# A transformer block with linear attention and routed experts: slot loops written out, opening and small orders changed

### What is the reference?

```python
mod = (_silu(L0_c) @ L0_wmod).reshape(4, 6, 1, -1)
sa, ca, ga, sb, cb, gb = (mod[:, i] for i in range(6))
ga = (2 * (ga >= 0) - 1) * jnp.maximum(jnp.abs(ga), 0.25)   # gb likewise
h = _layernorm(x) * (1 + ca) + sa
# attention: q, k = elu(.) + 1; S += k v^T, z += k over the tokens; out = (S q) / max(z q, EPS)
x = x + ga * attention(h, w_qkv, w_out)
h = _layernorm(x) * (1 + cb) + sb
# experts: softmax of h @ w_router.T, top 2, places by cumulative count, those over capacity dropped
y = sum(combine[:, e:e+1] * (silu(h @ w_gate.T) @ w_down[e].T) for e in range(8))
return x + gb * y
```

### Which lines change?

The slots of ScalarE, VectorE, GpSimd and TensorE are all written out, and what each does early is spread over the first slots. In the opening the loads are split and reordered, the modulation's products come in slots -4 and -2, VectorE makes the first group's low parts, and the fill of the slot rows is issued by ScalarE in slot 3. For each group: the placing (`place_expert`, `place_token`) moves behind the first step of the division of the scaled sums, ScalarE's copy of the attention's columns goes ahead of the second transposed half, the products with the low parts come last in a projection's first block, and the rows are sent as four pairs spaced over the slots.

```diff
-        def run_slots(eng, slot, early=None, early_at=1):
-            for it in (-1, 0, 1):
...
-            with eng.Fori(2, TILES // 8 - 1) as it:
-                for j in range(8):
-                    slot(it, j, 24 + j)
...
+        def run_slots(slot, early=None):
+            for n in range(-8, TILES + 10):
+                slot(n // 8, n % 8, n)
+                if early and n < 8:
+                    early(n + 8)
...
@@ GpSimd, slot_
                 if leaving and gn != GROUPS:
                     send(2 * q)
-                if q == 0 and group_ok(gn + 1):
+                if leaving and q == 0 and gn != GROUPS:
+                    if tile_ok(n):
+                        pool.wait_ge(knt_full, T + 1)
+                    send(1)
+                if q == 0 and group_ok(gn + 1) and gn >= 0:
...
-                if leaving and gn != GROUPS:
-                    send(2 * q + 1)
+                if leaving and q == 1 and gn != GROUPS:
+                    send(3)
@@ ScalarE, opening
-            act.dma_start(wmod_sb, wmod).then_inc(c_in, 16)
-            act.wait_ge(wr_zero, 1)
-            for dst, src in ((w_qkv_raw, wqkv), (w_o[:], wo), (w_r[:, :, 0:E], wr), (w_g_raw, wg)):
-                act.dma_start(dst, src).then_inc(w_in, 16)
-            act.wait_ge(consts, N_CONST)
-            act.dma_start(xe[:, 0:D + 4].rearrange("(p n) r -> p n r", p=P),
...
+            act.dma_start(wmod_sb[:, :, 0:2 * D], wmod[:, :, 0:2 * D]).then_inc(wm_in[0], 16)
+            act.dma_start(w_qkv_raw, wqkv).then_inc(wq_in, 16)
...
+                if j == 11:
+                    act.wait_ge(consts, N_CONST)
+                    act.dma_start(xe[:, 0:D + 4].rearrange("(p n) r -> p n r", p=P),
...
@@ ScalarE, slot_
-                if stage1 and q == 0:
-                    stage1_transposed(it, G, 1, bcol)
-                    stage1_hi(G, 0)
                 if tile_ok(n - 1):
...
                     act.activation(ATs[:].rearrange("p c i -> p (c i)"), MA[:, 0:D], ACT.Copy).then_inc(at_done, 1)
                 if stage1 and q == 0:
+                    stage1_transposed(it, G, 1, bcol)
+                    stage1_hi(G, 0)
                     stage1_hi(G, 1)
@@ VectorE, early and slot_
+                if j == 4:
+                    for cidx in range(DC):
+                        dve.wait_ge(h_hi, cidx + 1)
+                        dve.tensor_tensor(hT[:, 1, cidx, :], hT_raw[:, cidx, :], hT[:, 0, cidx, :].bitcast(F32),
+                                          ALU.subtract).then_inc(h_lo, 1)
...
-                    place_ids(it, gp)
-                if tile_ok(n - 1):
-                    normalise_heads(T, between)
+                    if tile_ok(n - 1):
+                        normalise_heads(T, lambda: place_expert(gp), lambda: place_token(gp))
...
+                elif tile_ok(n - 1):
+                    normalise_heads(T, between, between)
+                if q == 0 and group_ok(gn + 2) and gn >= 1:
+                    ln1_stats(it, G, gp)
@@ TensorE, stage1_qk
-                    pe.wait_ge(h_lo, 2 * N + 2)
+                    pe.wait_ge(h_hi, 2 * N + 2)
...
-                for cc in range(DC):
-                    for i, (hp, wp) in enumerate(SPLIT):
+                for i, (hp, wp) in enumerate(SPLIT):
+                    if m == 0 and hp == 1:
+                        pe.wait_ge(h_lo, 2 * N + 2)
+                    for cc in range(DC):
```

More of the change, by code:

```diff
@@ L149, in adaln_block @@
         Smf = Sm[:].rearrange("p a h i -> p (a h i)")
-        mod12 = Smf[0:BATCH, DC * 6 * D:(DC * 6 + 4) * D].rearrange("p (k d) -> p k d", k=4)
-        tmp, sgn = (EX[0:BATCH, i, :].rearrange("p (k d) -> p k d", k=2) for i in range(2))
+        tmp, sgn = (KT[0:BATCH, 1, i, :].rearrange("p (k d) -> p k d", k=2) for i in range(2))
         wmod_sb = Smf[:, 0:DC * 6 * D].rearrange("p (a n) -> p a n", a=DC)
@@ L158, in adaln_block @@
         w_qkv_raw = Hf[:, 0:DC * 3 * D].rearrange("p (c n) -> p c n", c=DC)
+        mod12 = Hf[0:BATCH, 2048:2048 + 4 * D].rearrange("p (k d) -> p k d", k=4)
         w_g_raw = h2T[:]
@@ L193, in adaln_block @@
         w_in = sem("w_in")
+        wq_in = sem("wq_in")
+        wm_in = [sem("wm_in_sa_ca"), sem("wm_in_rest")]
         c_in = sem("c_in")
@@ L284, in at_least @@
                 eng.wait_ge(s, n)
-        def run_slots(eng, slot, early=None, early_at=1):
-            for it in (-1, 0, 1):
-                for j in range(8):
-                    slot(it, j, it * 8 + j)
-                    if early and it == -1 and j == early_at:
-                        early()
-            with eng.Fori(2, TILES // 8 - 1) as it:
-                for j in range(8):
-                    slot(it, j, 24 + j)
[L296 to L300, removed]
+        def run_slots(slot, early=None):
[3 more added lines that the diff above has]
+                    early(n + 8)
         def tile_ok(n):
@@ L319, in _ @@
             sp.dma_start(X[:, 0:GT, :], xg[0]).then_inc(x_in[0], 16)
+            sp.wait_ge(x_in[0], 16)
+            sp.dma_start(wmod_sb[:, :, 2 * D:6 * D], wmod[:, :, 2 * D:6 * D]).then_inc(wm_in[1], 16)
             sp.dma_start(X[:, GT:2 * GT, :], xg[1]).then_inc(x_in[1], 16)
+            sp.wait_ge(wr_zero, 1)
+            for dst, src in ((w_o[:], wo), (w_r[:, :, 0:E], wr), (w_g_raw, wg)):
+                sp.dma_start(dst, src).then_inc(w_in, 16)
             sp.wait_ge(gate_fix, 5)
             sp.dma_start(mod_rows, mod12.rearrange("p k d -> p (k d)")).then_inc(mb_in, 16)
+            for k in range(2):
+                sp.wait_ge(x_in[k], 16)
+                sp.dma_start(X[:, (2 + k) * GT:(3 + k) * GT, :], xg[2 + k]).then_inc(x_in[k], 16)
             sp.wait_ge(mb_in, 16)
@@ L326, in _ @@
                          mod_rows[:, 0:3 * D].unsqueeze(0).to_broadcast([P, BATCH, 3 * D])).then_inc(mb_in, 16)
-            with sp.Fori(1, GROUPS // 2) as i:
+            with sp.Fori(2, GROUPS // 2) as i:
                 for k in range(2):
@@ L511, in _ @@
             pool.wait_ge(consts, N_CONST)
-            run_slots(pool, slot_)
+            run_slots(slot_)
             def down_lo(ep, k):
@@ L552, in _ @@
             act.dma_start(cT[:], c).then_inc(c_in, 16)
-            act.dma_start(wmod_sb, wmod).then_inc(c_in, 16)
-            act.wait_ge(wr_zero, 1)
-            for dst, src in ((w_qkv_raw, wqkv), (w_o[:], wo), (w_r[:, :, 0:E], wr), (w_g_raw, wg)):
-                act.dma_start(dst, src).then_inc(w_in, 16)
-            act.wait_ge(consts, N_CONST)
-            act.dma_start(xe[:, 0:D + 4].rearrange("(p n) r -> p n r", p=P),
-                          erow[:].to_broadcast([P, SLOTS // P, D + 4])).then_inc(init_out, 16)
@@ L561, in _ @@
-            act.wait_ge(c_in, 32)
-            act.activation(cS[:], cT[:], ACT.Silu).then_inc(c_silu, 1)
[L564 to L569, removed]
@@ L571, in _ @@
-            act.wait_ge(w_in, 64)
-            act.activation(w_qkv[:, 0], w_qkv_raw, ACT.Copy).then_inc(w_hi, 1)
-            def early():
-                act.activation(w_g[:, 0], w_g_raw, ACT.Copy).then_inc(w_hi, 1)
+            act.dma_start(wmod_sb[:, :, 0:2 * D], wmod[:, :, 0:2 * D]).then_inc(wm_in[0], 16)
+            act.dma_start(w_qkv_raw, wqkv).then_inc(wq_in, 16)
+            act.wait_ge(c_in, 16)
+            act.activation(cS[:], cT[:], ACT.Silu).then_inc(c_silu, 1)
+            act.wait_ge(wq_in, 16)
@@ new lines, in _, with early @@
+            act.activation(w_qkv[:, 0], w_qkv_raw, ACT.Copy).then_inc(w_hi, 1)
+            def early(j):
+                if j == 3:
+                    act.wait_ge(mod_mm, 1)
+                    act.activation(saca[:, 0:DC, :], MA[:, 0:DC * BATCH].rearrange("p (a b) -> p a b", a=DC),
+                                   ACT.Copy).then_inc(mod_ev, 1)
+                    act.activation(saca[:, DC:2 * DC, :],
+                                   MA[:, DC * BATCH:2 * DC * BATCH].rearrange("p (a b) -> p a b", a=DC),
+                                   ACT.Copy, bias=1.0).then_inc(mod_ev, 1)
+                    act.wait_ge(mod_ev, 2)
+                if j == 9:
+                    act.wait_ge(w_in, 48)
+                    act.activation(w_g[:, 0], w_g_raw, ACT.Copy).then_inc(w_hi, 1)
+                if j == 11:
+                    act.wait_ge(consts, N_CONST)
+                    act.dma_start(xe[:, 0:D + 4].rearrange("(p n) r -> p n r", p=P),
+                                  erow[:].to_broadcast([P, SLOTS // P, D + 4])).then_inc(init_out, 16)
@@ L593, in stage1_qk @@
                 act.wait_ge(pj_full, 8 * N + m + 3)
-                if n_next == 0 and m == 0:
-                    act.wait_ge(gate_fix, 5)
                 if n_next >= 1 or m >= 2:
@@ L732, in _ @@
             act.wait_ge(dve_setup, 2)
-            act.wait_ge(mod_ev, 2)
-            run_slots(act, slot_, early, 4)
+            run_slots(slot_, early)
             def hidden(ep, s, n):
@@ L789, in _ @@
             dve.memset(VA[:], 1.0).then_inc(dve_setup, 1)
```

(84 more changed lines are left out.)

### What does the profiler show before the change?

The page is one execution under the profiler, slowest core; times in us unless marked ns, Lnnn a source line. Parts: engine busy times, 40 slices in busy tenths (PEclk is TensorE's granted clock), DMA queues, the critical chain, the costliest instruction groups (busy, mean ns, idle before and its releaser), DMA issues.

```text
span 960.9 us, 25667 instructions
## 1 busy us (share of the span) xinstructions
PE 813.1 (85%) x9384; PEld 661.1 (69%) x9384; DVE 605.2 (63%) x1806; ACT 490.4 (51%) x1001; POOL 514.5 (54%) x638
## 2 busy tenths in 40 slices
PE   4799999899798879979879889973099999999994
PEld 2676766666566657656656666752099999999994
DVE  4456676776567748657675775775156665676762
ACT  3555665565455536545554646532065555455541
POOL 2212455664456536546564665565635665576564
PEclk9899999999899989989999999996599999999997
DMA  9995113213233223314121221211356666677663
GB/s 310 319 265 145 38 32 105 87 56 117 42 102 87 58 90 67 103 29 97 66 54 63 33 70 45 33 57 41 99 134 150 143 141 131 144 148 139 132 110 44
DMA packets 71027, 99.10 MB, mean 103 GB/s; under 512 B 7795, under 2 KB 52851, under 8 KB 70793
## 3 DMA queue, kind: packets, MB, share of 16 engines
q1 hardware_dynamic: 37912, 52.09, 20.5%
q0 software_dynamic: 21760, 31.66, 15.4%
q10 hardware_dynamic: 11248, 13.81, 4.9%
HBM read 46.84 MB, written 63.36 MB: 115 GB/s over the span
## 4 chain that ended last, share of the span: by engine, by line
PE 56%; DVE 14%; issue 12%; ACT 6%; POOL 4%; DMA 4%; another core or an unknown queue 2%; ACTq 1%; DVEq 0%; POOLq 0%; SPq 0%
PE SCW L1380 9%; PE PJ L1242 8%; DVE Sm L827 7%; PE MD L1217 7%; PE SCW L1150 5%; PE SCW L1395 5%; PE MD L1395 4%; PE SCW L1186 4%; PE SCW L1176 2%; PE SCW L1170 2%; DMA out<-EX,desti 2%; PE PJ L1228 2%; PE PJ L1269 2%; POOL slot_rows L473 2%
## 5 line engine op out<-in xcount | busy, mean ns | idle before, releaser
L827 DVE TENSOR_TENSOR Sm<-SCW,tri 128x1024 f32<-128x1024 f32 x128 | 150.6, 1219 | 72.0 <-PE SCW L1150 69.9
L473 POOL DMA_INDIRECT slot_rows<-Hrow,sloti x128 | 127.1, 993 | 39.8 <-issue 39.2
L533 POOL DMA_INDIRECT out<-EX,desti x80 | 127.7, 1596 | 31.4 <-issue 31.3
L1242 PE MATMUL PJ<-hT,w_qkv 128*128 128x512 f32 x384 | 110.0, 423 | 6.9 <-POOL hT L483 6.5
L499 POOL TENSOR_TENSOR X<-X,og 128x256 f32 (+1 forms) x64 | 46.7, 730 | 104.7 <-DVE og L1022 104.7
L1186 PE MATMUL SCW<-Sm,VA 128*17 128x128 f32 x2048 | 89.7, 278 | 10.2 <-issue 10.0
L483 POOL TENSOR_TENSOR hT<-N,hT 128x512 fp32r<-128x512 f32 x32 | 41.4, 1315 | 100.5 <-ACT hT L588 100.5
L1242 PEld LDWEIGHTS PJ<-hT,w_qkv 128*128 128x128 f32 x384 | 72.3, 195 | 26.0 <-issue 12.5
L1217 PE MATMUL MD<-w_o,ATs 128*128 128x256 f32 x256 | 76.1, 422 | 11.2 <-ACT ATs L704 10.7
L1150 PE MATMUL SCW<-QM,KT 32*128 32x256 f32 x1024 | 73.9, 402 | 8.8 <-ACT QM L643 5.9
L601 ACT ACTIVATE EX<-PJ 128x512 f32<-128x512 f32 x64 | 38.0, 594 | 74.3 <-PE PJ L1242 71.1
(11 more groups left out here) (186 smaller groups left out, 1921.5 us busy)
## 6 DMA issues: line engine op xcount, KB each, us to landing
Hrow<-slot_rows SPq DMA_DIRECT2D x32, 516.0 KB
slot_rows<-erow ACTq DMA_DIRECT2D x1, 10400.0 KB, 57.8
X<-x SPq DMA_DIRECT2D x16, 512.0 KB, 4.8
out<-X SPq DMA_DIRECT2D x16, 512.0 KB
Hrow<-mod_rows SPq DMA_DIRECT2D x16, 512.0 KB, 8.2
QT<-slot_rows SPq DMA_DIRECT2D x8, 516.0 KB
slot_rows<-Hrow,sloti POOLq DMA_INDIRECT x128
N<-wd SPq DMA_DIRECT2D x4, 512.0 KB
```

What stands on the lines that cost most here:

```text
L473: pool.indirect_dma_start(xe, bass.IndirectOffsetOnAxis(sloti[:, 1 - gp, k, t:t + 1], 0), Hrow[:, 1 - gp, t, :], None, bounds_check=SLOTS ...
L533: pool.indirect_dma_start(out, bass.IndirectOffsetOnAxis(desti[s % 2][:, a:a + 1], 0), Ys[s % 2][:, a, :], None, bounds_check=TOK - 1, oob ...
L827: dve.tensor_tensor(o.rearrange("p c (k w) -> p c k w", k=2), SCW[:, 2 * pair:2 * pair + 2, :].rearrange("p k (c w) -> p c k w", c=DC), tr ...
L1242: last = mm(PJ[m % 2][:], w_qkv[:, wp, cc, m * P:(m + 1) * P], hT[:, hp, cc, :], start=(cc + i == 0), stop=(cc == DC - 1 and i == len(SPLI ...
```

### How long did it take before?

| | before |
|---|---|
| median of 3 runs | 966.11 us (962.51 to 967.9) |
| profiled execution, its own time | 962.76 us |
| span of its profile | 960.9 us |
| TensorE matmuls busy | 813.1 us (85%) |
| VectorE, GpSimd, ScalarE busy | 605.2, 514.5, 490.4 us |
| mean granted TensorE clock | 0.948 |
| instruction queues, moved | 1.34 and 0.20 MB |

### What did the forecast say?

The prediction took TensorE to set the pace in the attention stage, with the expert stage untouched. From 966 us it took 44 for the loop, 10 for the placing and 5 for the opening: 907 us, range 888 to 930.

### What happened to the run time?

New time over old: 0.9344, so faster.

| | before | after |
|---|---|---|
| median of 10 runs | 967.01 us (962.49 to 972.67) | 904.05 us (899.22 to 906.63) |
| ratio, with 95% interval | | 0.9344 (0.9314 to 0.9374) |
| profiled execution, its own time | 962.76 us | 911.61 us |
| span of its profile | 960.9 us | 909.9 us |
| TensorE matmuls busy | 813.1 us | 795.4 us |

The kernel is 6.6% faster. The profiled execution of after is 5 us slower than the slowest of the timed ones. Where it lost them is not shown; its last stretch, the experts, takes 270.9 us, and between 264.8 and 271.1 us in the profiles of the other kernels. So the traces are compared stage by stage here.

The account below looks back on a forecast made before the run.

Parts of the forecast that it names:

- the loop: Attention stage: writing out the loop brings its ten groups from 403.7 us to 359.6 us, 44 us less.
- the sends: Attention stage: spreading GpSimd's sends of rows was counted at nothing beside the other terms.
- ten at 35.96 us would take 359.6: Attention loop: each of its ten groups, written out, would take the 35.96 us of a group in straight code.
- The placing: Attention groups: placing the routing behind the scaled sums saves half of at most 21 us of TensorE waits, 10 us.
- The opening: Start of the kernel: VectorE making the low parts and reordered loads cut the first projection's 6.07 us wait, 5 us.
- The rival: Ten written-out groups each pay six pauses of about 1 us at issue, about 972 us; slower was given 0.04.

### Why the time was forecast well, and two of its terms were not

The forecast was 907 us and the kernel took 904.05 us, but two errors of the sum cancelled: the loop was counted at 44 us and gave about 30, the sends at nothing and gave 27. That it came this close is in part luck.

The main causes of the gain of 63 us are two. One is the turn of TensorE's loop: with TensorE's slots alone written out the kernel of before took 937.06 us, with all four engines' 935.85 us, against 964.3 us; and the changed kernel with only TensorE's loop put back took 932.68 us, 29 us more. The other is the spacing of GpSimd's sends of rows: with only the sends put back close together the changed kernel took 929.91 us, 27 us more. The later placing of the routing is worth 6 to 9 us (909.77 us with it put back), the earlier copy of the columns nothing (900.41 us with it put back).

*The loop, forecast at 44 us.* The loop's ten groups were to fall from 403.7 us to ten times 35.96 us. The mechanism was right: TensorE bounds the attention stage, the loss sits at the turn as idle time and a slow clock, and it went. The size was wrong, about 30 us. The step that was off is "ten at 35.96 us would take 359.6", a group of straight code as the measure of a loop's group. That group was the last but one: VectorE and ScalarE have no layer norm to make for two groups ahead there (74 instructions of VectorE against 83 to 86), and TensorE's wait for the scaled sums is 0.69 us in it and 1.5 us elsewhere. The loop of before held a better measure, its first and last group, which no turn touches: 37.7 us each. Ten of these are 377 us, 27 us less than 403.66, and the ten groups written out with the old orders took 373.15 us.

*The engine that holds the turn.* At the turn, the kernel before names ScalarE's masked queries as what TensorE waited 2.87 us for. That was not so: with ScalarE, VectorE and GpSimd still looping, TensorE's written-out program alone took 26.2 us off the ten groups. No run shows what TensorE itself waits for at the turn, but the queues that bring in instructions (packets, MB, share) bear on it:

```profile
q8 instruction: 82, 1.34, 0.6%
q8 instruction: 71, 1.16, 0.6%
q8 instruction: 4, 0.07, 3.4%
```

The first line is the whole kernel before, the second the kernel after. With TensorE alone written out the queue moved 71 packets, and with TensorE's loop put back into the changed kernel 82, so the eleven are those of TensorE's loop. The third line is 249 to 260 us of before, about the turn: four packets, where no 11 us of the ten groups after have more than two. That TensorE waits there for these packets is argued from their place and not shown. The Trainium skill, page "Runtime: NRT & Kernel Launch", section "Instruction fetch mechanics", says it so: "A taken branch whose target isn't in the current 2-page window forces a DMA fetch of the target page before execution can continue". The trace agrees for TensorE, with these packets and 2.87 and 2.78 us of idle time at one turn; for the other three engines writing out brought only the difference of 937.06 and 935.85 us.

*The sends, counted at nothing.* This step failed outright: the prediction gave the spread sends no gain and no reason for it, and they are worth 27 us. Two pairs of sends in close order, four transfers, together with the output's store, stopped TensorE and held ScalarE up once in each group. A row was there before, stops at issue within runs of like products between 170 and 530 us (us in total, times, longest):

```profile
PE SCW L1186 <- issue: 8.0, 15, 1.0
```

Even 8 to 11 us, estimated from such listed waits after the result, was too small, since a stop also stretches the products ahead of it, delays ScalarE and can lower the clock behind it: 1.16 us listed, 2.7 us lost on the spot, and 1.84 us for each of the ten groups (374.40 against 355.96 us).

*The placing, forecast at 10 us.* Right: 6 to 9 us. TensorE's wait for the scaled sums was 1.5 us for a group, and 0.5 us of it was gain; the rest was waited for elsewhere.

*The opening, forecast at 5 us.* Not run alone. The first projection started 8.4 us earlier (17.71 against 26.07 us), then VectorE waited 4.40 us for the modulation rows, and by the third group 3.0 us were left in the profiled execution; the four other kernels with the new opening reached that group at 96.64 to 102.35 us, against 104.66 us before. The order of the products with the low parts was not run alone either; the parts that were run add up to the 63 us without it.

*The rival, code that has to be brought in once.* Written-out code was to pause at issue six times in each of ten groups, for about 972 us (sixty pauses of 1 us on 907 us are 967). It did not come: the groups of straight code are even, at 35.6 us, and the two instruction queues moved 1.16 and 0.29 MB against 1.34 and 0.20 MB before.

### What carries over to other kernels?

Before a group of straight code is taken as the measure for one in a loop, see that it does the same work; a loop's own first and last pass are the better measure. A stop of an engine inside a run of like instructions, with no wait in the program there, is a reason to look at what the DMA queues do in that microsecond and to spread the transfers. Reading a wait in a list as gain overstates it where another engine is nearly late too (1.5 us gave 0.5), and understates it where the stop also slows what surrounds it (1.16 us gave 1.84).

### What did the runs show of the hardware that I had not expected?

With GpSimd's sends in close order, TensorE slows down and then halts, and ScalarE is late with it, while four indirect sends and a store of 512 KB are under way, with nothing in the program to hold them: from about 259 to 262.1 us in the group shown, and once in each of the ten groups. With the same transfers in pairs set apart TensorE's stops there are at most 0.2 us in those groups. By what path the transfers hold the two engines up the trace does not show; the queue that follows TensorE's loop brought in no instructions between 256 and 263 us. Whether the four sends do it without the store was not tried.

A turn of a hardware loop costs TensorE some 5 us in the group that ends with it, and in this kernel also a stretch at the lower clock (0.95 granted over the group, eight transposes in 1.97 instead of 1.06 us), while the turns of the other three engines, which have idle time to spare here, cost the kernel next to nothing (937.06 against 935.85 us).
